# Transformer layer with attention and a mixture of experts: the first block's projections inside its own periods, gathers paced by the attention steps, queries copied by VectorE

## The diff under test

`FIRST` keeps five jobs: both transposes and `K0`, `Q0`, `V0`. The other ten jobs of block 0 each take one of block 0's first ten periods, and its eight `P` jobs have 41 periods in place of 51. The weights are loaded in the order in which these jobs use them, each part with a semaphore of its own. The values of a query tile are copied to the other row half by two VectorE copies right after it is emptied from PSUM, and the DMAs that did this are gone. The loads and the layer norm of the blocks after are placed some periods later in block 0.

In block 15 every gather waits for its own attention step (`3 * t + 6`), where before the first seven waited for none and the others for `3 * (t - 7) + 8`; the last slice loads (`slice_`) stand between the gathers, where before all came ahead of them. The small scatters of token numbers stand beside slice loads. In the end phase the step `early` of the second column half is done inside the loop over the first half, and its results' reads (`r2`) no longer wait for all of these steps.

```diff
@@ -53,6 +53,11 @@
         plan += [(None, 0, None)] * 6
         return plan
     nx = pj + 1
+    if pj == 0:
+        spans = (5, 5, 5, 5, 5, 5, 5, 6)
+        for kind, i in (("V", 1), ("K", 1), ("K", 2), ("V", 2), ("V", 3),
+                        ("K", 3), ("G", 0), ("Q", 1), ("Q", 2), ("Q", 3)):
+            plan.append(((kind, 0, i), UNITS[kind], None))
     between = [[], ["K0", "Q0"], ["V0", "K1"], ["Q1", "V1"], ["K2"], ["V2"],
                [], [], ["K3", "Q2", "V3", "Q3"]]
     for n, ic in enumerate(_ics(pj)):
@@ -80,8 +85,7 @@
-FIRST = [("T", 0, 0), ("T", 0, 1), ("G", 0, 0)] + [
-    (k, 0, i) for i in range(4) for k in ("K", "Q", "V")]
+FIRST = [("T", 0, 0), ("T", 0, 1), ("K", 0, 0), ("Q", 0, 0), ("V", 0, 0)]
 
 
 def _numbers():
@@ -136,13 +140,26 @@
     g.dma_start(out=T["ident"][:], in_=T["idin"]).then_inc(S["ident"], 16)
     g.dma_start(out=T["wgs"][:], in_=T["wg"]).then_inc(S["wg"], 16)
     W = T["W"]
-    for c in range(8):
-        for m, name in ((1, "wk"), (0, "wq")):
-            g.dma_start(out=W[m][:, c * 1024:(c + 1) * 1024], in_=T[name][c]
-                        ).then_inc(S["w%d" % (c // 2)], 16)
-        if c < 2:
-            g.dma_start(out=W[2][:, c * 4096:(c + 1) * 4096], in_=T["wv"][c]
-                        ).then_inc(S["wv"], 16)
+    def weights(kind, i):
+
+        for c in (2 * i, 2 * i + 1):
+            g.dma_start(out=W[kind == "k"][:, c * 1024:(c + 1) * 1024],
+                        in_=T["w" + kind][c]).then_inc(S["w%s%d" % (kind, i)],
+                                                       16)
+
+    def value_weights(dc):
+        g.dma_start(out=W[2][:, dc * 4096:(dc + 1) * 4096], in_=T["wv"][dc]
+                    ).then_inc(S["wv%d" % dc], 16)
+
+    weights("k", 0)
+    weights("q", 0)
+    value_weights(0)
+    weights("k", 1)
+    weights("k", 2)
+    value_weights(1)
+    weights("k", 3)
+    for i in range(1, 4):
+        weights("q", i)
     g.dma_start(out=T["tri"][:], in_=T["trin"]).then_inc(S["tri"], 16)
 
     def slab(n):
@@ -175,7 +192,8 @@
         slab(n)
     slice_(1)
     slice_(2)
-    for h in range(NP):
+    sent = 0
+    for h in range(NP - 1):
         first = 13 * (h // 2) + (3 if h % 2 == 0 else 8)
         count = 5 if h % 2 == 0 else 8
         for k in range(count):
@@ -186,14 +204,13 @@
                 break
             if first + k < len(LOADS):
                 slice_(first + k)
+                if h >= 8 and sent < 2 * NTO:
+                    scatter(sent)
+                    sent += 1
         if h + 1 < NP:
             for s in range(NSLAB - 8, 8):
                 g.wait_ge(S["slabfree"], 7 * h + s - (NSLAB - 8) + 1)
                 slab(8 * (h + 1) + s)
-                if 8 <= h < 12:
-                    scatter(8 * (h - 8) + s)
-            if 8 <= h < 12:
-                scatter(8 * (h - 8))
             if h % 2 == 1:
                 slice_(first + 7)
 
@@ -201,13 +218,19 @@
     g.wait_ge(S["xdst0"], 32 * 4)
     g.wait_ge(S["xdst1"], 32 * 4)
     g.wait_ge(S["xdum"], 16)
+    tiles = _ics(NP - 1)
+    late = 13 * ((NP - 1) // 2) + 8
     for t in range(NT):
-        if t == GAPT:
+        slot = 3 * t + 6
+        while late < len(LOADS) and LOADS[late][4] and \
+                LOADS[late][4][1] == NP - 1 and \
+                14 * (tiles.index(LOADS[late][4][2]) + 1) <= slot:
+            slice_(late)
+            late += 1
+        g.wait_ge(S["av"], 128 * (NP - 1) + slot)
+        if t == 0:
             g.wait_ge(S["xn"], 2 * NP)
-        if t == GAPT + 4:
             g.wait_ge(S["bgfill"], JOBNO[("Q", NP - 1, 3)] + 1)
-        if t >= GAPT:
-            g.wait_ge(S["av"], 128 * (NP - 1) + 3 * (t - GAPT) + 8)
         g.indirect_dma_start(
             out=T["xr"](t), out_offset=None, in_=T["xd"],
             in_offset=bass.IndirectOffsetOnAxis(
@@ -238,7 +261,7 @@
     ac.wait_ge(S["init"], 1)
     rstd(0)
     for i in range(128 * NP):
-        if i % 128 == 8 and i // 128 + 1 < NP:
+        if i == 22 or i % 128 == 8 and 128 < i < 128 * (NP - 1):
             rstd(i // 128 + 1)
         ac.wait_ge(S["score"], i + 1)
         if i >= NPT:
@@ -439,13 +462,17 @@
                 pe.wait_ge(S["exp"], i - 1)
             if pj == 0 and p == 0:
                 pe.wait_ge(S["bgfree"], len(FIRST))
-                pe.wait_ge(S["swap"], 128)
+                pe.wait_ge(S["swap"], 2)
+            elif pj == 0 and p in (2, 4, 6):
+                pe.wait_ge(S["bgfree"], JOBNO[("K", 0, p // 2)] + 1)
+            elif pj == 0 and p == 16:
+                pe.wait_ge(S["swap"], 8)
             elif p == 0:
                 pe.wait_ge(S["bgfree"], JOBNO[("K", pj, 3)] + 1)
-                pe.wait_ge(S["swap"], 128 * pj + 64)
+                pe.wait_ge(S["swap"], 8 * pj + 4)
             elif p == 8 and pj > 0:
                 pe.wait_ge(S["bgfree"], JOBNO[("Q", pj, 3)] + 1)
-                pe.wait_ge(S["swap"], 128 * (pj + 1))
+                pe.wait_ge(S["swap"], 8 * (pj + 1))
             scores(i)
             scores(i + 1)
             if job and job != running:
@@ -456,6 +483,10 @@
                 pe.wait_ge(S["exp"], i)
                 if p == 1 and pj > 0:
                     pe.wait_ge(S["bgfree"], JOBNO[("V", pj, 3)] + 1)
+                elif p == 1:
+                    pe.wait_ge(S["bgfree"], JOBNO[("V", 0, 1)] + 1)
+                elif p == 5 and pj == 0:
+                    pe.wait_ge(S["bgfree"], JOBNO[("V", 0, 3)] + 1)
                 values(i - 2)
                 values(i - 1)
             if behind:
@@ -607,6 +638,14 @@
             dst = T["KA" if kind == "K" else "QA"][par]
             dv.tensor_copy(dst[:, i * 512:(i + 1) * 512], bank[:, 0:512]
                            ).then_inc(S["bgfree"], 1)
+            if kind == "Q":
+                dv.drain()
+                for h in range(2):
+                    dv.tensor_copy(
+                        T["QB"][par][64 * h:64 * h + 64,
+                                     i * 512:(i + 1) * 512],
+                        dst[64 - 64 * h:128 - 64 * h,
+                            i * 512:(i + 1) * 512]).then_inc(S["swap"], 1)
 
     def outputs(G):
 
@@ -831,6 +870,13 @@
                                 T["gts"][:, 2 * tt + 1:2 * tt + 2],
                                 w, ALU.mult, ALU.add).then_inc(S["fin"], 1)
 
+    def early(tt):
+
+        dv.wait_ge(S["late%d" % tt], 32)
+        dv.scalar_tensor_tensor(T["x2"](tt), T["y2"](tt), T["yab"][:, 0:1],
+                                T["x2"](tt), ALU.mult, ALU.add
+                                ).then_inc(S["pre"], 1)
+
     for n in range(NTO):
         x, w, r, _ = T["F"][n % NF]
         dv.wait_ge(S["zact"], n + 1)
@@ -838,14 +884,14 @@
         dv.tensor_tensor(w, w, x, ALU.add)
         dv.wait_ge(S["rback%d" % (n % NF)], 16 * (n // NF + 1))
         add_routed(w, r, n)
-    for tt in range(NTO):
-        dv.wait_ge(S["late%d" % tt], 32)
-        dv.scalar_tensor_tensor(T["x2"](tt), T["y2"](tt), T["yab"][:, 0:1],
-                                T["x2"](tt), ALU.mult, ALU.add
-                                ).then_inc(S["pre"], 1)
+        if n >= 10:
+            early(2 * n - 20)
+            early(2 * n - 19)
+    for tt in range(12, NTO):
+        early(tt)
     for tt in range(NTO):
         dv.wait_ge(S["zact"], NTO + tt + 1)
-        dv.wait_ge(S["late%d" % tt], 48)
+        dv.wait_ge(S["rows%d" % tt], 16)
         add_routed(T["x2"](tt), T["r2"](tt), tt)
 
 
@@ -859,17 +905,6 @@
                          in_=T["xb"][r:r + 128, :]
                          ).then_inc(S["xload%d" % th], 16)
 
-    def swap(pj, i):
-
-        par = pj % 2
-        sy.wait_ge(S["bgfree"], JOBNO[("Q", pj, i)] + 1)
-        for h in range(2):
-            sy.dma_start(
-                out=T["QB"][par][64 * h:64 * h + 64, i * 512:(i + 1) * 512],
-                in_=T["QA"][par][64 - 64 * h:128 - 64 * h,
-                                 i * 512:(i + 1) * 512]
-                ).then_inc(S["swap"], 16)
-
     def spill(pj, ic):
         e, dc = divmod(pj, 2)
         m = 8 * pj + _ics(pj).index(ic)
@@ -900,18 +935,19 @@
     sy.dma_start(out=T["idd"], in_=T["dumin"]).then_inc(S["idinit"], 16)
     sy.dma_start(out=T["xd"][2 * OWN:2 * OWN + 128, :],
                  in_=T["xn"][0][:, 0:1024]).then_inc(S["xdum"], 16)
-    for i in range(4):
-        swap(0, i)
     for pj in range(NP):
         if 1 <= pj <= 8:
             sy.wait_ge(S["yblock"], 4 * pj)
             sy.dma_start(out=T["yd"][pj - 1], in_=T["y"][:]
                          ).then_inc(S["ystore"], 16)
-        if pj + 2 < NP:
+        if pj + 2 < NP and pj > 0:
             x_load(pj + 2)
-        if pj + 1 < 8:
+        if 1 < pj + 1 < 8:
             xd_store(pj + 1)
         for p, (job, _, _) in enumerate(PLAN[pj]):
+            if pj == 0 and p == 13:
+                x_load(2)
+                xd_store(1)
             if pj == NP - 1 and p == 8:
                 sy.wait_ge(S["spill0"], 16 * 60)
```

(24 more changed lines are left out.)

## What the kernel has to compute

```python
xn = _layernorm(x)
# attention; the plain reshape makes each 256-token block its own "head"
Q = (xn @ Wq.T).reshape(H, b, s, dkh)   # K, V alike
atten = softmax(einsum('hbqd,hbkd->hbqk', Q, K))
out = einsum('hbqk,hbkd->hbqd', atten, V).reshape(b, s, -1)
y = out + xn
a = (y - mean(y, (1, 2))) / sqrt(var(y, (1, 2)) + EPS)
# experts
top_logits, top_idx = top_k(xn @ w_gate.T, 2)
gates = scatter of softmax(top_logits)
f = sum over e of gates[:, e] * ((xn @ w_in[e].T) @ w_out[e].T)
x = x + a + f
```

## Where the time went without the edit

| what | value |
|---|---|
| time, median of 3 runs | 2845.23 us (2839.97 to 2856.43) |
| the profiled execution's own time | 2839.97 us |
| its span, slowest core | 2838.4 us |
| spans of cores 0 to 3 | 2838.4, 2825.7, 2835.0, 2824.4 us |
| spans of cores 4 to 7 | 2777.3, 2794.5, 2805.3, 2773.1 us |
| TensorE matmul busy | 2533.9 us (89%) |
| ScalarE busy | 2058.3 us (73%) |
| VectorE busy | 614.7 us (22%) |
| GpSimd busy | 283.8 us (10%) |
| TensorE's share of the chain that ended last | 80% |
| DMA's share of that chain | 8% |
| exponential (line 246), 2048 of them | mean 1021 ns |

### Profiler output for the unedited kernel

How to read it: one execution, slowest core, us unless ns; L and a number is a source line. 1 busy time by engine, 2 the same in 40 slices (tenths; PEclk the granted TensorE clock), 3 DMA queues, 4 the chain that set the end, 5 groups by cost and what they waited for, 6 DMA issues and landing times.

```text
span 2838.4 us, 70959 instructions; the slowest of 8 cores (2773.1 to 2838.4 us)
## 1 busy us (share of the span) xinstructions
PE 2533.9 (89%) x27984; PEld 1427.4 (50%) x28460; DVE 614.7 (22%) x1331; ACT 2058.3 (73%) x2174; POOL 283.8 (10%) x412
## 2 busy tenths in 40 slices
PE   3899999999999999999989889998999999968992
PEld 2455555555555555555545445554555555535431
DVE  2112121212112121222121121211112121101446
ACT  0687878788787878788867768786787878858132
POOL 2000000000000000000010100101000000041351
PEclk9999999999999999999999999999999999989996
DMA  9736383537444472637374582737544462565388
GB/s 176 150 58 136 70 154 70 107 74 133 99 83 102 83 139 57 124 70 139 70 60 80 77 122 55 101 70 83 101 79 88 73 118 55 124 153 159 123 262 274
DMA packets 109632, 308.66 MB, mean 109 GB/s; under 512 B 19824, under 2 KB 48640, under 8 KB 93696
## 3 DMA queue, kind: packets, MB, share of 16 engines
q0 software_dynamic: 44320, 203.06, 43.7%
q1 hardware_dynamic: 64992, 101.04, 11.6%
HBM read 429.97 MB, written 48.27 MB: 168 GB/s over the span
## 4 chain that ended last, share of the span: by engine, by line
PE 80%; DMA 8%; issue 5%; ACT 2%; DVE 2%; another core or an unknown queue 1%; SPq 1%; POOL 1%; DVEq 0%; ACTq 0%; POOLq 0%
PE P_BG L313 30%; PE P_S L401 18%; PE P_OA L420 16%; PE P_BG L381 8%; DMA slab<-wout 5%; PE P_BG L365 3%; PE P_S L475 3%; ACT PT L246 2%; DMA W<-wq 1%; PE P_BG L329 1%; DMA out<-wf 1%; DVE xnT L589 1%; PE P_BG L475 1%; PE P_S L495 0%
## 5 line engine op out<-in xcount | busy, mean ns | idle before, releaser
L246 ACT ACTIVATE PT<-P_S 128x1024 bf16<-128x1024 f32 x2048 | 1988.6, 1021 | 605.4 <-PE P_OA L420 467.6
L313 PE MATMUL P_BG<-slab,slice 128*128 128x512 bf16 x3695 | 966.7, 383 | 100.5 <-issue 58.1
L420 PEld LDWEIGHTS P_OA<-VB,PT 128*128 128x128 bf16 x16384 | 636.7, 98 | 253.1 <-issue 49.4
L420 PE MATMUL P_OA<-VB,PT 128*128 128x65 bf16 x16384 | 667.5, 193 | 34.9 <-issue 30.1
L313 PEld LDWEIGHTS P_BG<-slab,slice 128*128 128x128 bf16 x4096 | 335.0, 98 | 703.0 <-issue 419.1
L401 PE MATMUL P_S<-QA,KA 64*128 64x512 bf16 x2048 | 621.0, 384 | 23.3 <-ACT PT L246 10.8
L401 PE MATMUL P_S<-QB,KA 64*128 64x512 bf16 x2048 | 620.7, 383 | 4.7 <-issue 3.3
L584 DVE CAST mst<-P_BG 128x512 bf16<-128x512 f32 x128 | 88.5, 691 | 1092.1 <-PE P_BG L313 1092.1
L381 PE MATMUL P_BG<-xnT,W 128*128 128x256 bf16 x2048 | 248.1, 275 | 21.4 <-DMA W<-wq 13.7
L158 POOL DMA_DIRECT2D slice<-win x104 | 55.5, 535 | 1929.6 <-PE P_BG L313 1903.7
L381 PEld LDWEIGHTS P_BG<-xnT,W 128*128 128x128 bf16 x2048 | 191.8, 98 | 98.4 <-issue 76.3
(11 more groups left out here) (113 smaller groups left out, 769.9 us busy)
## 6 DMA issues: line engine op xcount, KB each, us to landing
slice<-win POOLq DMA_DIRECT2D x104, 1024.0 KB, 10.2
slab<-wout POOLq DMA_DIRECT2D x128, 512.0 KB, 16.5
xstage<-xb SPq DMA_DIRECT2D x32, 512.0 KB, 7.1
md<-mst SPq DMA_DIRECT2D x128, 128.0 KB, 9.3
ma<-md SPq DMA_DIRECT2D x10, 1024.0 KB, 13.4
xd<-xn SPq DMA_DIRECT2D x16, 512.0 KB, 18.3
QB<-QA SPq DMA_DIRECT2D x128, 64.0 KB, 7.0
mb<-md SPq DMA_DIRECT2D x6, 1024.0 KB, 20.1
```

Source lines behind the costliest of these rows:

```text
L246: ac.activation(T["PT"][:, (i % NPT) * 1024:(i % NPT + 1) * 1024], T["pS"][i % 3][:, 0:1024], AF.Exp, bias=-EXPS).then_inc(S["exp"], 1)
L313: mm = pe.matmul(bank[:, 0:512], sl[:, kt * 128:(kt + 1) * 128], T["slab"][m % NSLAB][:, (kt % 4) * 512: (kt % 4 + 1) * 512], start=(kt == ...
L420: mm = pe.matmul(OA[:, qt * 66:qt * 66 + 65], T["PT"][:, (i % NPT) * 1024 + h * 512 + qt * 128: (i % NPT) * 1024 + h * 512 + (qt + 1) * 12 ...
```

## On the chip

Faster: a run takes 3.2% less time than it did.

The changed kernel takes 2759.18 us, the median of 4 runs, beside 2849.91 us (4 runs) for the kernel before on the same chip: a ratio of 0.9679, 95% interval 0.9643 to 0.9715. One of the changed kernel's runs, 3001.01 us, had one die at a lower granted clock; such runs are left out of every ratio and of the times of the experiments, and without it the changed kernel's median is 2756.2 us (2755.36 to 2762.59).

The account below looks back on a forecast made before the run. The prediction took TensorE as busy nearly all the time in the middle, and summed 14 (start) + 30 (block 15) + 5 (end) = 49 us, from 2845 to 2796 us, with 2768 to 2822 in 8 cases of 10.

Parts of the forecast that it names:

- Three other places move.: Whole kernel: only the start, block 15 and the end change, giving 14, 30 and 5 us; TensorE's middle work stays.
- Block 15, forecast 30 us: Block 15: ScalarE's 33.8 us wait is DMA needs, instruction fetch included, behind 29 back-to-back gathers; pacing saves 30 us.
- The start, forecast 14 us net: Before scores: they begin near 40 us, not 78, less moved matmuls and first P job's waits; 14 us net.
- 18 us of moved matmuls: Block 0: matmuls of ten jobs moved out of the start lengthen this block by about 18 us.
- The copies on VectorE cost nothing in the middle, since it is busy 22%: Middle blocks: two short VectorE copies replacing the query transfer add no time, VectorE being busy 22%.
- The end, forecast 5 us: End phase: most adds move into the loop before, second-half result reads start earlier; 5 us, as VectorE itself limits.
- the sixteen adds: End phase: sixteen adds of 743 ns, 12 us in a row, stand ahead of the second half's result reads.

## Afterwards

### Why the gain was right in sign and missed by half

**The main cause of the outcome.** The time fell from 2850 to 2759 us because of two changes in when GpSimd issues indirect DMAs. Small scatters no longer stand between the slab loads of blocks 8 to 11, which cut blocks 8 to 12 from 815.6 to 771.4 us in the mean (825 to 768 us on the two slowest cores); and block 15's gathers are no longer issued in a burst, which ended a standstill of some 36 us on one die. With these two parts alone, on another chip, the kernel took 2747.2 us, some 10 us less than with the whole change.

**The step that failed: "in the middle TensorE is busy nearly all the time, and the change leaves its work alone. Three other places move."** There was a fourth place, and it was the largest. The scatters' move was in the diff, and the forecast gave it no term. The scatters are next to nothing in bytes (32 of 512 bytes each), but they stood between the slab loads, the 512 KB loads of expert weights for TensorE's background products, on GpSimd's queue. With scatters between them the slabs of blocks 8 to 11 landed 6.0 us apart in the mean, and 3.3 us apart with the scatters moved away; at the end of block 8 the DMA engines read as busy at 74 GB/s instead of 158. Moving the scatters alone took blocks 8 to 12 from 816 to 767 us, and putting them back into the changed kernel took them to 806. The Trainium skill, page "DMA: Bandwidth & Descriptors", section "Two DMAs through the same engine are not ordered", says that within one queue of one SDMA engine descriptors start in order. By that rule a slab's transfer cannot start ahead of the scatter before it, and the traces agree in part: with the same eight scatters behind the seven slabs instead, the first four slabs of a group landed 3.6 us apart. The last three, still in flight when the scatters came, landed 4.9 us apart and up to 10.8 us, so a scatter seems to slow also what stands ahead of it. Why a scatter this small costs so much is open. That order gained nothing in all: the kernel took 2830.5 us, against 2824.5 us for the kernel before on that chip, and one die also stood for some 8 us while the eight scatters went out in a row. The signs were on the page of the kernel before: eights in the middle of TensorE's row, and slab loads with 5% of the chain that ended last, some 140 us. Asked by stretches, the trace puts all of these 140 us between 1285 and 2140 us, in blocks 8 to 12. The forecast has no term for either sign.

**Block 15, forecast 30 us: 36 us, the place and the size right and the reason open.** The forecast took ScalarE's wait near the end for a stall made by the burst of gathers. With the gathers back in a burst behind the last slice loads in the changed kernel, block 15 took 169 to 173 us again on one die and 132.5 us on the other. The forecast's reason, that instruction fetches stand behind the burst, stays unproved. Between 2466 and 2500 us of that run no instruction packet reached a standing core and three reached one that ran. That fits the reason but doesn't show it, as a core that stands for another reason asks for no instructions either. The same page of the Trainium skill, section "Queues, rings and completion order", has each SDMA engine take turns between queue rows packet by packet, by which a fetch should not wait for a whole burst; no run here shows how long a fetch waited. Open is also why one die is hit and the other is not; it seems to go with the chip. On the second chip cores 4 to 7 were the longer ones in all four runs of the kernel before, and on the third cores 0 to 3 in all five.

**The start, forecast 14 us net: the terms were too small on both sides.** Scores began 47 us earlier (38 forecast) and block 0 grew by 40 us (the forecast had 18 us of moved matmuls and some of the rest for waits), so 7 us were left. Block 0's first P job starts at 69 us in the changed kernel, when the first slab lands, and waits for one slab after the other until 92 us, 12.5 to 15.2 us in all on each core, because the slabs are still queued behind 6 MB of weights. The DMA engines are busy throughout that stretch in both kernels (a share of 1.0 from 60 to 100 us), so most of what the earlier start won came back as this wait and as the moved matmuls.

**"The copies on VectorE cost nothing in the middle, since it is busy 22%": wrong by about 1 us a block.** With the queries brought by DMA again (blocks 1 to 15) blocks 1 to 14 took 13.4 us less than in another kernel with the copies on the same chip. A query copy is short, 289 ns, and 22% is an average. At a block's end VectorE has one long chain, and TensorE waits at the end of it for the attention accumulator. The timeline of VectorE in the changed kernel at such a place (core 0):

```profile
379.53 0.69 DVE L639 CAST QA<-P_BG 128x512 bf16<-128x512 f32 x1 [2.19 <-PE P_BG L404]
380.31 0.60 DVE L644 COPY QB<-QA 64x512 bf16<-64x512 bf16 x2
380.95 2.47 DVE L580 BATCH_NORM_STATS2 bst<-xstage 128x6 f32<-128x512 f32 x4
383.50 0.28 DVE L585 BATCH_NORM_AGGREGATE mv<-bst 128x2 f32<-128x12 f32 x2
383.85 0.17 DVE L588 COPY mv<-mv 128x2 f32<-128x2 f32 x1
383.95 0.18 DVE L659 RECIPROCAL r<-P_OA 128x4 f32<-128x4 f32 x1
384.21 0.42 DVE L662 TENSOR_TENSOR tmp<-P_OA,r 128x256 f32<-128x256 f32 x1
```

The two copies stand ahead of the statistics and of the output that frees the accumulator; TensorE's wait for that output is 11.0 us in all on the page:

```profile
L443 PE MATMUL P_OA<-VB,PT 128*128 128x65 bf16 x16384 | 664.6, 193 | 17.1 <-DVE tmp L662 11.0
```

With the queries brought by DMA again the wait for this output is no longer named in this row of the page, and that kernel took 2740.2 us:

```profile
L442 PE MATMUL P_OA<-VB,PT 128*128 128x65 bf16 x16384 | 665.1, 193 | 5.1 <-ACT PT L268 2.6
```

**The end, forecast 5 us: nothing.** From the last exponentiation to the end took 225.9 us before and 226.6 us after. The reads of the second half's results began 193.5 us after the last exponentiation on core 0 before, 191.5 us on the same core after and 197.5 us on core 3. The forecast counted the sixteen adds, 12 us in a row, that stood ahead of these reads, but SyncE's wait for them was only 2.8 us on core 0. The reads are issued behind SyncE's loop over the first half, twelve of the adds are now in VectorE's part of that loop, and SyncE's wait for VectorE in it grew from 0.5 to 12.0 us on core 0.

**The sum.** Forecast 14 + 30 + 5 = 49 us. Measured from the slowest core before to the slowest core after: 8 at the start, 36 in block 15, 57 in blocks 8 to 12, less 9 in the blocks with copies and 7 at the end, 85 us. The missing fourth place is larger than the 36 us between these two sums; the other terms together came out 21 us under their forecast.

### What to carry to other kernels

Read a diff for every DMA that changes its place in a queue, however small, and look in the profile for the transfer that stands behind it: the bytes say nothing of its price. A DMA share near 1.0 with few GB/s, at a place where issues come as fast as elsewhere, is a queue held up by a transfer that isn't the large one. Spread indirect DMAs over the compute steps, and don't cost a small copy by an engine's average load: ask what stands behind it in the engine's order at that moment.

### What the runs showed of the hardware

- Scatters of 128 numbers of 4 bytes, issued between 512 KB loads on GpSimd's queue, cut what the DMA engines moved from 158 to 74 GB/s over 30 us, at a DMA share of 0.95 and 0.98. The loads landed 6.0 us apart in the mean of blocks 8 to 11, and 3.3 us without the scatters between them.
- With 28 or more gathers issued 1.25 us apart, TensorE, ScalarE and VectorE of all four cores of one die stood for 36 us or more, and the other die lost nothing (block 15: 169 to 180 us against 132.5 us in four kernels); with gathers 3.3 us apart neither die stood. Eight scatters in a row went with some 8 us lost on that die. During such a standstill TensorE's granted clock fell to 0.50, the 1.2 GHz level.
- A VectorE copy of 64 x 512 bf16 values to the other 64 rows took 289 ns.
